# Other orders of loads, fills and semaphore clearing where three stages of a transformer block meet

### What is the reference?

```python
def ffn(h):                                  # router over 64 experts, top 8
    scores = softmax(h @ router_weight.T + router_bias)
    w = keep_top(scores, 8)                  # (tokens, 64), zero elsewhere
    return h * w.sum(-1, keepdims=True) + w @ expert_bias

x = x + 0.5 * ffn(layernorm(x))              # x: 2048 x 1024, f32
q, k, v = rope(h @ Wq.T), rope(h @ Wk.T), h @ Wv.T   # h = layernorm(x), 32 heads of 32, 8 of k and v
draft = causal(q @ k.T)
mask = keep_top(draft, 205)                  # for each row and head
x = x + softmax(q @ k.T / sqrt(32) + mask) @ v @ Wo.T
x = x + 0.5 * ffn(layernorm(x))
```

### What does the change do?

The block in front of stage A is dissolved: the first rows of x are the first transfer, the tables follow, and the fills are done inside tile 0 by GpSimd and VectorE. At the end of stage A, SyncE issues stage B's first loads (queries of four places, keys and values of group 0) into buffers that lie where the projection weights were, and GpSimd fills the ones in them during the last tile. In stage B's last places SyncE loads the output weights and the first three tiles of stage C into the upper halves of score and key buffers, which are not used any more once the places left are narrow. Stage C goes through the row tiles from 15 down to 0. The semaphores of stages A and B are cleared by GpSimd at the start of the next stage, and one barrier stands where there were two with the clearing between them.

```diff
-        wqkv = sb("wqkv", [P, DC, QKV])
+        with nc.sbuf_tensor("wqkv", [P, DC, QKV], F32, side="right") as wqkv:
+            pass
+        on_right = lambda n, s, d=F32: keep.enter_context(nc.sbuf_tensor(n, s, d, side="right"))
+        b.q_sb = on_right("q_sb", [P, QS, 2, REP, P], BF16)
+        b.k_sb = on_right("k_sb", [P, 2, 2, S], BF16)
+        b.v_sb = on_right("v_sb", [P, 2, TILES, VP])
...
-        su = semaphores(nc, ctx, "w fill", "sa")
-        with nc.Block() as block:
-            @block.sync
-            def _(sp):
-                load_router(sp, b, dram, su["w"])
-                sp.dma_start(b.eye[:, :], dram["eye"]).then_inc(su["w"], 16)
-                sp.dma_start(future[:, :], dram["future"]).then_inc(su["w"], 16)
-                sp.dma_start(b.steps[:, :], dram["steps"]).then_inc(su["w"], 16)
-                sp.dma_start(b.tab[:, :, :], dram["tab"].rearrange("(t p) c -> p t c", p=P)).then_inc(su["w"], 16)
-                sp.wait_ge(su["w"], 8 * 16)
...
+            sm = semaphores(nc, keep, FFN_SEMS + "tables half fill tabs x1out var2 rstd2 h hT hTcopy qkv cosd sind vcopy rot qkT "
...
+            b.stale = [*sm.values(), *loaded, *angles, *chunk]
+            b.qload = [keep.enter_context(nc.semaphore(f"b_q{n}")) for n in range(QS)]
+            b.kload = [keep.enter_context(nc.semaphore(f"b_k{n}")) for n in range(2)]
+            b.vload = [keep.enter_context(nc.semaphore(f"b_v{n}")) for n in range(2)]
...
                         sp.dma_start(b.x[:, t % U, :], x_dram[rows, :]).then_inc(loaded[t % U], 16)
                         if t == 0:
+                            sp.dma_start(b.eye[:, :], dram["eye"]).then_inc(sm["tables"], 16)
+                            load_router(sp, b, dram, sm["tables"])
+                            sp.dma_start(future[:, :], dram["future"]).then_inc(sm["tables"], 16)
+                            sp.dma_start(b.steps[:, :], dram["steps"]).then_inc(sm["tables"], 16)
+                            sp.dma_start(b.tab[:, :, :], dram["tab"].rearrange("(t p) c -> p t c", p=P))\
+                                .then_inc(sm["tables"], 16)
                             for c in range(DC):
                                 sp.dma_start(wqkv[:, c, :], dram["wqkv"][c * P:(c + 1) * P, :]).then_inc(chunk[c], 16)
                         yield 26
...
+                    sp.wait_ge(sm["qkv"], TILES)
                     sp.wait_ge(sm["out"], 16 * TILES)
+                    load_queries(sp, b, dram, 0)
+                    load_keys(sp, b, dram, 0)
+                    for place in range(1, QS - 1):
+                        load_queries(sp, b, dram, place)
+                    load_values(sp, b, dram, 0)
...
+                        if t == 0:
+                            pe.wait_ge(sm["tables"], 8 * 16)
+                            pe.wait_ge(sm["half"], 2)
...
+                        yield -10
+                        if t == 0:
+                            nc.gpsimd.memset(b.mhalf[:, :], -0.5).then_inc(sm["half"], 1)
+                            nc.gpsimd.memset(b.ones[:, :], 1.0).then_inc(sm["half"], 1)
+                            pool.wait_ge(sm["half"], 2)
                         yield 3
                         rstd_pool(nc, pool, t, sm["var"], t + 1, sm["rstd"], b)
+                        yield 4
+                        if t == 0:
+                            nc.gpsimd.memset(moments[:, :, :, :], 0.0)
+                            nc.gpsimd.memset(moments16[:, :, :, :, :], 0.0)
+                            nc.gpsimd.memset(k1[:, :, :, :], 1.0).then_inc(sm["fill"], 1)
                         yield 26
                         pool.wait_ge(sm["xn"], t + 1)
...
+                        if t == TILES - 1:
+                            pool.wait_ge(sm["qkv"], TILES)
+                            plink(nc.gpsimd.memset(b.v_sb[:, :, :, HD:VP], 1.0))
+                            plink(nc.gpsimd.memset(b.k_sb[ONES_AT:ONES_AT + PARTS_OF_MAX, :, 1, :], 1.0))
...
+                        yield 7
+                        if t == 0:
+                            nc.vector.memset(b.ones16[:, :], 1.0)
+                            nc.vector.memset(b.minus[:, :], -1.0)
+                            nc.vector.memset(b.tiny[:, :], 2.0 ** -126)
+                            dve.wait_ge(sm["tables"], 8 * 16)
+                            nc.vector.tensor_copy(b.eye16[:, :], b.eye[:, :])
+                            nc.vector.tensor_scalar(b.eye16_minus[:, :], b.eye[:, :], -1.0, None, ALU.mult)
+                            nc.vector.tensor_copy(b.future16[:, :], future[:, :])
...
-            clear(nc, [*sm.values(), *loaded, *angles, *chunk])
+            nc.all_engine_barrier()
+
+
+def c_rows(t):
+    return slice((TILES - 1 - t) * P, (TILES - t) * P)
+
+
+def load_tile_c(sp, b, dram, t):
+    sp.dma_start(b.c_xn[:, t % U, :], dram["attn"][c_rows(t), :]).then_inc(b.c_loaded[t % U], 16)
+    sp.dma_start(b.c_x[:, t % U, :], dram["x1"][c_rows(t), :]).then_inc(b.c_loaded[t % U], 16)
+
+
+def load_wo(sp, b, dram):
+    for c in range(DC):
+        sp.dma_start(b.wo[:, c, :], dram["wo"][c * P:(c + 1) * P, :]).then_inc(b.c_chunk[c], 16)
 
...
-        wo = sb("wo", [P, DC, D])
...
                         yield -17
                         if t >= U:
                             sp.wait_ge(sm["out"], 16 * (t - U + 1))
-                        sp.dma_start(b.xn[:, t % U, :], dram["attn"][rows, :]).then_inc(loaded[t % U], 16)
-                        sp.dma_start(b.x[:, t % U, :], dram["x1"][rows, :]).then_inc(loaded[t % U], 16)
+                            load_tile_c(sp, b, dram, t)
                         if t == 0:
-                            for c in range(DC):
-                                sp.dma_start(wo[:, c, :], dram["wo"][c * P:(c + 1) * P, :]).then_inc(chunk[c], 16)
                             load_router(sp, b, dram, sm["router"])
                         yield 57
                         sp.wait_ge(sm["x1"], t + 1)
-                        sp.dma_start(out[rows, :], b.x[:, t % U, :]).then_inc(sm["out"], 16)
+                        sp.dma_start(out[c_rows(t), :], b.x[:, t % U, :]).then_inc(sm["out"], 16)
...
+                    for sem in b.stale:
+                        nc.gpsimd.sem_clear(sem)
...
-        q_sb = sb("q_sb", [P, QS, 2, REP, P], BF16)
-        k_sb = sb("k_sb", [P, 2, 2, S], BF16)
-        v_sb = sb("v_sb", [P, 2, TILES, VP])
-        sc = sb("sc", [P, SCS, REP, S])
+        q_sb, k_sb, v_sb, sc, keys = b.q_sb, b.k_sb, b.v_sb, b.sc, b.keys
+        qload, kload, vload = b.qload, b.kload, b.vload
         mk = sb("mk", [P, 2, REP, S], BF16)
-        keys = sb("keys", [P, 2, S])
         junk = sb("junk", [P, 2, S], F8)
...
-                load_q(0)
-                load_k(0)
-                for p in range(1, QS - 1):
-                    load_q(p)
-                load_v(0)
+                def load_outer():
+                    sp.wait_ge(sm["mask"], REP * (last_wide + 1))
+                    sp.wait_ge(sm["go"], last_wide + 1)
+                    for n in range(2):
+                        sp.wait_ge(written[n], 16 * ((N - TILES + U - 1 - n) // 2 + 1))
+                    for t in range(U):
+                        load_tile_c(sp, b, dram, t)
+                    load_wo(sp, b, dram)
...
+                    if j == last_wide + 4:
+                        load_outer()
...
+                for sem in stale_a:
+                    gp.sem_clear(sem)
...
-                link(v.memset(v_sb[:, :, :, HD:VP], 1.0))
-                v.memset(k_sb[ONES_AT:ONES_AT + PARTS_OF_MAX, :, 1, :], 1.0).then_inc(sm["fill"], 1)
+                v.memset(fb[:, :], 0.0).then_inc(sm["fill"], 1)
...
-        clear(nc, [*sm.values(), *kload, *vload, *qload, *written])
+        nc.all_engine_barrier()
...
-        phase_b(nc, b, dram)
+        phase_a(nc, b, x, dram, ctx)
+        b.sc = sb("sc", [P, SCS, REP, S])
+        b.keys = sb("keys", [P, 2, S])
+        spare = [b.sc[:, n, h, S - D:] for n in range(SCS) for h in range(REP)] + [b.keys[:, n, S - D:] for n in range(2)]
+        b.wo, b.c_x, b.c_xn = Rows(spare[0:DC]), Rows(spare[DC:DC + U]), Rows(spare[DC + U:DC + 2 * U])
+        b.c_chunk = [ctx.enter_context(nc.semaphore(f"c_chunk{c}")) for c in range(DC)]
+        b.c_loaded = [ctx.enter_context(nc.semaphore(f"c_load{t}")) for t in range(U)]
+        phase_b(nc, b, dram, ctx)
```

More of the change, by code:

```diff
@@ L232, in linker, with __init__, __getitem__ @@
     return link
+class Rows:
+    def __init__(self, parts):
+        self.parts = parts
+    def __getitem__(self, key):
+        rows, n, cols = key
+        return self.parts[n][rows, cols]
 def ffn_buffers(nc, ctx, b, phase):
     sb = lambda n, s, d=F32: ctx.enter_context(nc.sbuf_tensor(f"{phase}_{n}", s, d))
-    b.x = sb("x", [P, U, D])
-    b.xn = sb("xn", [P, U, D])
     b.xT = sb("xT", [P, U, DC, P])
@@ L262, with phase_a @@
 FFN_SEMS = "x bn var rstd xn xT xTcopy logits negmax expd mix mixT mixTcopy mixed x1 vchain pchain out "
```

(64 more changed lines are left out.)

### What does the profiler show before the change?

The page is one execution under the profiler, slowest core; times in us unless marked ns, Lnnn a source line. Parts: engine busy times, 40 slices in busy tenths (PEclk is TensorE's granted clock), DMA queues, the critical chain, the costliest instruction groups (busy, mean ns, idle before and its releaser), DMA issues. The chain is left out here.

```text
span 3954.5 us, 54267 instructions
## 1 busy us (share of the span) xinstructions
PE 3221.4 (81%) x15864; PEld 1498.5 (38%) x15864; DVE 3179.6 (80%) x6410; ACT 2664.7 (67%) x4577; POOL 1420.4 (36%) x3980
## 2 busy tenths in 40 slices
PE   6999957888598778887886678898777889887997
PEld 3444423333243333333433333343333334333444
DVE  4777759899898798998986899998698999882333
ACT  1222228898598688987886799898688988881111
POOL 1222215343244543443454343444444444350000
PEclk9999977999799889999997899999989999998998
DMA  3111121000010110000101000010110000002221
GB/s 121 67 69 67 67 69 24 11 10 10 6 23 16 26 31 11 10 10 7 25 20 35 13 13 10 9 24 13 25 31 11 13 8 10 13 17 99 80 80 48
DMA packets 221896, 123.85 MB, mean 31 GB/s; under 512 B 188196, under 2 KB 206884, under 8 KB 221476
## 3 DMA queue, kind: packets, MB, share of 16 engines
q1 hardware_dynamic: 221476, 119.36, 10.7%
HBM read 76.28 MB, written 42.99 MB: 30 GB/s over the span
## 5 line engine op out<-in xcount | busy, mean ns | idle before, releaser
L939 PE MATMUL banks<-pT,v_sb 128*65 128x512 f32 x2176 | 1148.9, 611 | 70.9 <-ACT oT L1043 69.5
L1028 ACT ACTIVATE pT<-banks 128x512 f32<-128x512 f32 x1088 | 635.7, 592 | 340.4 <-PE banks L911 335.4
L1158 DVE TENSOR_SCALAR_CACHE_REDUCE sc<-banks 128x1024 f32<-128x1024 f32 (+7 forms) x768 | 674.6, 904 | 73.5 <-PE banks L888 45.6
L886 PE MATMUL banks<-k_sb,q_sb 128*128 128x512 bf16 (+3 forms) x1280 | 475.9, 372 | 258.5 <-DVE sc L1158 222.0
L1185 DVE MAX8 near<-keys 128x8 f32<-128x256 f32 (+14 forms) x480 | 653.4, 1361 | 16.5
L1019 ACT ACTIVATE junk<-sc,tiny 128x256 fp8e4<-128x256 f32 (+14 forms) x480 | 598.9, 1250 | 37.2 <-DVE sc L1170 35.8
L1019 ACT ACTIVATE junk<-sc,t_all 128x256 fp8e4<-128x256 f32 (+14 forms) x480 | 600.4, 1251 | 33.2 <-DVE sc L1158 32.1
L905 PE MATMUL banks<-q_sb,k_sb 128*128 128x512 bf16 x1088 | 430.1, 395 | 214.5 <-ACT pT L1028 97.0
L1019 ACT ACTIVATE junk<-sc,tt 128x256 fp8e4<-128x256 f32 (+14 forms) x480 | 597.8, 1248 | 4.2 <-POOL tt L1069 4.2
L888 PE MATMUL banks<-k_sb,q_sb 96*128 96x512 bf16 (+3 forms) x1280 | 463.9, 373 | 0.0
L911 PEld LDWEIGHTS banks<-eye,mk 128*128 128x128 bf16 x4352 | 347.0, 100 | 280.4 <-issue 35.6
(11 more groups left out here) (230 smaller groups left out, 4394.6 us busy)
## 6 DMA issues: line engine op xcount, KB each, us to landing
q_sb<-scratch_qk SPq DMA_DIRECT2D x896, 32.0 KB, 1.9
scratch_qk<-parts SPq DMA_DIRECT2D x16, 960.0 KB, 3.7
a_x<-in_x SPq DMA_DIRECT2D x16, 512.0 KB, 4.4
scratch_x<-a_x SPq DMA_DIRECT2D x16, 512.0 KB, 3.0
scratch_attn<-o_sb SPq DMA_DIRECT2D x128, 64.0 KB, 1.6
c_xn<-scratch_attn SPq DMA_DIRECT2D x16, 512.0 KB, 3.7
c_x<-scratch_x SPq DMA_DIRECT2D x16, 512.0 KB, 4.6
out<-c_x SPq DMA_DIRECT2D x16, 512.0 KB, 2.6
```

The lines of the kernel that those rows point to most:

```text
L886: nc.tensor.matmul(r_slot(n)[:, j:j + wj], q_sb[:, p % QS, 0, h, :], k_sb[:, group[p] % 2, 0, col:col + wj], start=True, stop=False)
L939: nc.tensor.matmul(psum[0:VP, 6, :], v_sb[:, group[p] % 2, kb, :], pT[:, n % PTS, :], start=(kb == 0), stop=(kb == blocks[p] - 1)).then_in ...
L1028: nc.scalar.activation(pT[:, tn % PTS, :], psum[:, 4 + n % 2, :], ACT.Exp, scale=SCALE)\
L1158: v.tensor_scalar(sc[:, p % SCS, h, c * CHUNK:c * CHUNK + w], r_slot(n)[:, 0:w], 0.0, None, ALU.add, ALU.max, accum_out=mx[:, p % 4, c, h: ...
```

### How fast was the old version?

| what | value |
| --- | --- |
| time, median of 3 runs | 3960.39 us (3957.46 to 3961.6) |
| time of the profiled execution | 3956.24 us |
| its span in the profile | 3954.5 us |
| TensorE (PE) busy | 3221.4 us, 81% |
| VectorE busy | 3179.6 us, 80% |
| ScalarE busy | 2664.7 us, 67% |
| GpSimd busy | 1420.4 us, 36% |
| granted TensorE clock, mean | 0.942 |

### Faster or slower?

The kernel needs nearly the same time, 0.28% less.

The changed kernel took 3953.73 us (median of 14 runs), the kernel before, in 14 runs beside it, 3963.36 us. The ratio is 0.9972, with a 95% interval of 0.9962 to 0.9982: the medians differ by 9.6 us and the ratio stands for 11 us, about half of the 22 us that were forecast, and 3953.73 us lies above the forecast range (3928 to 3950 us).

The account below looks back on a forecast made before the run. At the three seams no engine was taken as throughput-bound; a chain of transfers, small operations and barriers ends last. Gains of 6.4 + 4 + 2 + 8.5 + 1, about 22 us, gave 3938.5 us, between 3928 and 3950.

Parts of the forecast that it names:

- the start: Before stage A: first rows requested 7.4 us earlier, six small VectorE instructions take back about 1 us; net 6.4 us.
- The direction: Whole kernel: faster by over 0.2%, chance 0.93; within 0.2%, 0.05; slower by over 0.2%, 0.02.
- the two meetings of stages: Projection to attention, first score matmul 4 us sooner; attention to output, first transpose 8.5 us sooner.
- earlier queries: In attention: later queries also come sooner, which saves short TensorE stalls; 2 us.
- a sooner clock: Attention to output: a shorter idle time may let the clock rise sooner; 1 us.
- Projections to attention: SyncE's 36 transfers done near 572 us, first score matmul near 575 instead of 579.13: 4 us; shorter query stalls: 2 us.
- Attention to output: Store, barrier, clearing and loads of 11.4 us shrink to about 3: 8.5 us; clock rising sooner: 1 us.
- a risk: Attention's end: output stores queue behind 7 MB of early loads, VectorE waits; with a falling clock costs 30 us, giving 3968.

### Why was the prediction half right?

**The main cause.** The change makes the kernel about 10 us faster (3953.73 against 3963.36 us, ratio 0.9972, interval 0.9962 to 0.9982) because two waits between stages are shorter: 7.9 us where attention meets the output stage, 3.7 us where the projections meet attention. Another 3.2 us come from the start, and 3.9 us are given back at one place near the end of attention. These numbers come from two traces, one of each kernel, whose spans differ by 10.4 us. In another pair the two waits are shorter by 8.4 and 3.8 us, but the spans differ by 2.4 us only, as the attention loop of that trace of the kernel before, with some 17 us less at half clock, took 10 us less than the changed kernel's. The direction and the two meetings of stages were right. The sum was wrong: 22 us and 3938.5 us were forecast, with a range of 3928 to 3950 us. Its failed steps are the start (6.4 us forecast, 3.2 found), earlier queries (2 us forecast, 0.4 lost), a sooner clock (1 us forecast, 0.4 lost), and a stop near the end of attention that it put at nothing (3.9 us lost).

**The start: 6.4 us forecast, 3.2 found.** The forecast step was that the first rows come 7.4 us earlier and only 1 us of that is lost, to small VectorE instructions. The rows do come 7.4 us earlier, and the small instructions cost 0.4 us (19.16 against 18.76 us from tile 0's first to its second transposes). The step left out the fills that the change gives to GpSimd: they start at the moment when VectorE normalises the first tile, and that instruction takes 3.88 and 4.58 us in two traces instead of 0.81. With the fills held back until it was done it took 0.81 us again, and the first projection matmul came at 31.18 us instead of 34.31. The Trainium skill, "SBUF — State Buffer", section "Who interferes with whom", says that a `tensor_scalar` of VectorE in a two-port mode and GpSimd need the same pair of ports, and that whoever comes first keeps it for a whole instruction while the other stands. The traces agree: the normalisation ends 0.55 us behind the second fill in one of them (11.86 after 11.31 us), and the third fill then takes 1.30 us; in the other the third fill comes first and takes 0.76 us, and the normalisation ends 0.55 us behind that (12.49 after 11.94 us).

**A lower clock can take the rest.** In one trace of the changed kernel the granted clock fell to 1.2 GHz for 6.8 us at 45.6 us, while TensorE worked, and the lead shrank from 3.4 to 0.1 us; in the other it stayed at 2.4 GHz and 3.2 us remained. The stretch came in four of eight traces, one of them with the start undone, and in neither trace of the kernel before. What decides on it is open.

**Projections to attention: 4 + 2 us forecast, 3.7 found.** The first step, that SyncE's 36 transfers of 0.45 us end the stage near 572 us and the first scores come near 575, was right: 573.1 and 575.71 us. From the last store of queries to the first scores 27.4 or 27.5 us became 23.7, in every trace with the change. No run put this meeting alone back as it was, so its worth rests on the traces. The other step, that queries which come sooner save 2 us of short TensorE stalls, failed: from the first scores to the end of place 123 the changed kernel lost 0.4 us. TensorE's waits for queries did become shorter there, 12.1 us in five waits against 9.3 in four, but the time was not won: other work set the end.

**Attention to output: 8.5 + 1 us forecast, 7.9 found.** With rows and weights resident and the clearing moved, 3.0 us remain, as forecast; the kernel before took 11.4 us in one trace and 10.9 in the other. With these loads put back into the output stage and all else kept, this meeting took 10.1 us and the kernel 4.4 us more (3957.59 against 3953.18 us). So the loads are the larger part, and some 1 us is left to the clearing. The further 1 us from a sooner clock did not come in the two traces (-0.4).

**What the forecast named only as a risk, with another mechanism.** It feared that attention's output stores would queue behind 7 MB of early loads and VectorE wait for them, for 30 us. VectorE waited for no store in the last places. The loads do cost something, but elsewhere. Nearly every place of attention ends with a jump of VectorE over the code of a fall-back search that is rarely needed, and at place 124 of 0 to 127 VectorE stood 5.1 us behind that jump instead of 1.3. While it stands, the DMA engines are full with the loads, and the queue that brings instructions moves two packets. With the loads moved away it stood 2.28 us, and with the same loads spread so that none run during that stop 2.26: full DMA engines make 2.9 us of it. The step from 1.3 to 2.3 us stays unexplained; that it comes from where the code lies is a guess. The Trainium skill, "Runtime: NRT & Kernel Launch", section "Instruction fetch mechanics", says that a taken branch whose target is outside the two pages held forces a DMA fetch before the engine goes on; these traces agree as far as they go, with 1.3 to 3.1 us for the long stops where the DMA engines are at most a third busy and 4.8 to 5.2 us where they are full. That the lengthened wait is one for instructions is argued from this and from the two packets; what was varied is only the load on the DMA engines. That avoiding the stop would save time is not shown: in both variants without it the next two places ran at a lower granted clock (0.76 and 0.83 against 0.86 and 1.00) and took 3 us longer, while one trace of the kernel before had the short stop and 0.85 and 1.00. What lowers the clock there is open.

**What remains open.** With the start alone undone the kernel took 3969.29 us, 15.6 us more than changed. Some 4.4 us of this came before attention and 11 us in the attention loop. Two things differ there: 10 us of additional stops at such jumps, at places where the kernel before has them and the changed kernel has not, and about 21 us more at half clock. Neither is shown to be the cause. The changed kernel has 7.4 us fewer of these stops than the kernel before, place 124 apart, and won nothing by it; and at the same mean clock of 0.938 the kernel with the start undone is still slower (3967.6 to 3973.9 us against 3951.7 to 3958.5). So an edit in front of a loop of 3000 us went with a change of its time as large as the whole gain, and the worth of the start, 3.2 us in the traces, is not confirmed by a time. That it comes from where the jumps lie in the instruction stream was not tested alone. The medians of the kernel before differ by up to 4.6 us between sets of runs (3963.36 to 3968.01 us), so single terms of 2 or 3 us rest on the traces, not on the times.

### What carries over to other kernels?

A seam between stages can be priced from the timeline: what is the last thing before it, what is the first thing behind it, and what remains when loads and clearing have gone; here both estimates held within 1 us. For every operation that moves to make room, look at what runs on the neighbouring engine at that moment: fills on GpSimd beside VectorE's critical instruction took back 3 to 4 us of 7. And where loads are moved into a "free" stretch, look at the places where an engine jumps over code: with the DMA engines full such a stop was 2.9 us longer here, though spreading the loads saved nothing that could be measured.

### What did the runs show of the hardware?

- A 128 x 1024 f32 normalisation of VectorE took 0.81 us alone and 3.88 to 4.58 us beside GpSimd's fills, and it ended 0.55 us behind the second or the third of these.
- VectorE's stops behind a taken jump come at the same places in each execution of one program (place 33: 2.79 and 3.00 us; place 66: 2.77 and 2.95 us) and at other places in a program whose stream differs by a few instructions.
- The same stop grew from 2.3 to about 5 us with the DMA engines filled by bulk loads at some 410 GB/s.
- The loop of stage B, the same instructions on the same data, took 2989.3 and 2995.3 us in two executions of the kernel before, whose mean granted clocks of 0.942 and 0.939 stand for about 459 and 480 us of the span at half clock.
